# Window attention, convolution and feed-forward on eight cores: border copies by channel part, some of them issued before the band ends

### What does this kernel compute?

```python
V  = conv1x1(ln_c(x), Wv, bv)
QK = conv1x1(ln_c(x), Wqk, bqk)
q, k, v = windows(roll(concat(QK, V), -4))            # 3 heads of 32, 64 pixels a window
out  = roll(softmax(q * 32 ** -0.5 @ k.T + bias + mask) @ v, 4)
conv = depthwise5x5(reflect_pad(V, 2), Wdw) + bdw
x = x + conv1x1(conv + out, Wp, bp)
t = tokens(x)
t = t + qlinear(relu(qlinear(ln_t(t), W1, b1)), W2, b2)   # products in fp8e5, sums in fp16
```

### What does the change do?

The halo buffer is laid out by channel part, each in a region of `area` of its own, and the other buffers of `area` are sorted into these regions. The copies of the first part wait for the values alone and are issued by SyncE and ScalarE within the band's tail; those of the other parts wait for the stores whose buffers they overwrite, told apart by eight semaphores in place of two. The loop over the first two bands is unrolled. The next band's units go in pairs from unit 14 on, before from unit 16. The convolution takes a seventh bank, bank 3, and opens with six own groups ahead of the first halo group in place of five; bank 3 holds the first keys, so its first use waits for their store. VectorE's statistics buffer is one in place of three.

```diff
@@ -35,13 +35,17 @@
 UNITS_CORE = PLAIN * UNITS + UNITS_WRAP
 ROW = C * NB + 1
 PAD = 32
-AREA, KEPT = 9792, 5680
+AREA, KEPT = 10040, 5680
 
 KEY_RUNS = ((1, 2, 6, 2, 4), (0, 0, 2, 2, 8), (0, 0, 2, 0, 2), (1, 2, 6, 0, 2), (0, 6, 8, 0, 8), (1, 2, 6, 4, 8))
 FIRST_ROWS, OUTER, LAST_ROWS = 8, 20, 32
 CHUNK = 24
+PART = CHUNK * NB
+REGION = PART * (WROWS + 1)
 XIN_RING, XN_RING, T_RING = 6, 4, 7
+STORES = 8
 LAG = 2
+SINGLE = 14
 CONSTANTS_AT, PIECE = 12, 6
 STEPS = UN + LAG + 4
 VH = HD + 1
...
@@ -107,25 +111,43 @@
         h16 = [h16_all[:, 384 * k:384 * k + 384].rearrange("p (t c) -> p t c", t=4) for k in range(2)]
         q_s = keep(512)[0:C, :]
 
-        cut = cutter(area, AREA)
...
+
+        cut = region(0)
         p_s = cut(768).rearrange("p (a h j m) -> p a h j m", a=2, h=HEADS, j=2)
         pt_s = cut(768).rearrange("p (i m) -> p i m", i=2 * HEADS)
         o_s = cut(384).rearrange("p (j c) -> p j c", j=4)
+        rowmax, rden = cut(12), cut(12)
+
...
+
+        cut = region(2)
+        t_slots |= {k: flat_tile(cut) for k in (4, 5, 6)}
+        y16 = [cut(768, F16).rearrange("p (j n) -> p j n", j=3)]
+
+        cut = region(3, True)
+        t_slots |= {k: flat_tile(cut) for k in (0, 1)}
+        t_ring = [t_slots[k] for k in range(T_RING)]
+        y16.append(cut(768, F16).rearrange("p (j n) -> p j n", j=3))
         ht = [cut(256, F16)[0:C, :] for _ in range(2)]
-        y16 = [cut(768, F16).rearrange("p (j n) -> p j n", j=3) for _ in range(2)]
         z8 = [cut(384, F8).rearrange("p (j n) -> p j n", j=3) for _ in range(2)]
         o16 = cut(192, F16).rearrange("p (t c) -> p t c", t=4)
-        rowmax, rden = cut(12), cut(12)
-        tc = cut(384).rearrange("p (t c) -> p t c", t=4)
+        tc = flat_tile(cut)
         zt_s = cut(512)[0:C + 1, :]
 
         h8 = [h.rearrange("p t c -> p (t c)").bitcast(F8).rearrange("p (t c b) -> p t c b", t=4, b=2)[:, :, :, 1]
...
         block = ctx.enter_context(nc.Block())
 
         def over_bands(eng, body):
-            with eng.Fori(0, PLAIN - 1) as band:
-                body(band, False, False)
-            body(PLAIN - 1, False, True)
-            body(PLAIN, True, None)
+            for band in range(PLAIN + 1):
+                body(band, band == PLAIN, None if band == PLAIN else band == PLAIN - 1)
 
         def meet(eng, name):
...
@@ -238,7 +258,11 @@
 
         def step_of(u):
 
-            return (u, 0) if u < UN else (UN + (u - UN) // 2, (u - UN) % 2)
+            return (u, 0) if u < SINGLE else (SINGLE + (u - SINGLE) // 2, (u - SINGLE) % 2)
+
+        def last_values_step(nxt):
+
+            return None if nxt is None else step_of(units_of(nxt) - 1)[0] + 3
...
-        CONV_BANKS = 4, 5, 6, 7, 0, 1
-        OPEN = 4
+        CONV_BANKS = 4, 5, 6, 7, 0, 1, 3
+        OPEN = 5
...
-        def copy_borders(eng, w, wrap):
-
-            for k in range(2):
-                eng.wait_ge(s_st[k], 16 * UN // 2)
-            for c0 in range(0, C, CHUNK):
-                for to, of, parts, down, side in halo_copies(w):
-
-                    def copy(row, source, rows):
-                        eng.dma_start(view(area, ROW * row + NB * c0, parts, (ROW, rows), (1, NB * CHUNK), at=to),
-                                      view(v_own, PAD + ROW * source + NB * c0 + side, parts, (ROW, rows), (1, NB * CHUNK),
-                                           at=of)).then_inc(s_halo[c0 // CHUNK], 16)
-                    copy(0, 1 + down, WROWS if wrap and down == 1 else rows_of(wrap))
-                    if wrap and down == 1:
-                        copy(WROWS, 0, 1)
+        def copy_borders(eng, w, chunk, wrap):
+
+            if chunk == 0:
+                eng.wait_ge(s_ve, units_of(wrap))
+            for stored in ((), (9, 10), (11, 12, 13, 14), (15,))[chunk]:
+                eng.wait_ge(s_st[stored % STORES], 16 * UN // STORES)
+            for to, of, parts, down, side in halo_copies(w):
+
+                def copy(row, source, rows):
+                    eng.dma_start(view(area, REGION * chunk + PART * row, parts, (PART, rows), (1, PART), at=to),
+                                  view(v_own, PAD + ROW * source + PART * chunk + side, parts, (ROW, rows), (1, PART), at=of)
+                                  ).then_inc(s_halo[chunk], 16)
+                copy(0, 1 + down, WROWS if wrap and down == 1 else rows_of(wrap))
+                if wrap and down == 1:
+                    copy(WROWS, 0, 1)
...
+            copy_borders(sp, 0, 0, False)
 
             def body(band, wrap, nxt):
-                sp.wait_ge(s_ve, units_of(wrap))
-                copy_borders(sp, 0, wrap)
+                for chunk in range(1, C // CHUNK):
+                    copy_borders(sp, 0, chunk, wrap)
                 sp.wait_ge(s_arrived, 4)
                 sp.sem_clear(counted)
...
+                    if n == last_values_step(nxt):
+                        copy_borders(sp, 0, 0, nxt)
                     if store is not None:
                         sp.wait_ge(s_ob, store + 1)
-                        sp.dma_start(out[band * UN + store], flat(t_ring[store % T_RING])).then_inc(s_st[store % 2], 16)
+                        sp.dma_start(out[band * UN + store], flat(t_ring[store % T_RING])).then_inc(s_st[store % STORES], 16)
             over_bands(sp, body)
...
                 def out_of(g, k, w):
-                    return ps[64 * w:64 * w + 64, CONV_BANKS[g % 6], nb * k:nb * k + nb].rearrange(
+                    return ps[64 * w:64 * w + 64, CONV_BANKS[g % 7], nb * k:nb * k + nb].rearrange(
                         "p (r b) -> p r b", b=NB)
 
                 def from_own(g):
                     c0, n = groups[g]
                     if g == 3:
                         pe.wait_ge(s_o16, UN)
-                    if g >= 6:
-                        pe.wait_ge(s_ce, g - 5)
+                    if g == 6:
+                        pe.wait_ge(s_qk0_e, 1)
+                    if g >= 7:
+                        pe.wait_ge(s_ce, g - 6)
                     for k in range(n):
                         for w in range(2):
                             mm(out_of(g, k, w), conv_own[:, c0 + k, 64 * w:64 * w + 64],
@@ -531,7 +561,8 @@
                     for k in range(n):
                         for w in range(2):
...
+            copy_borders(act, 1, 0, False)
+
             def body(band, wrap, nxt):
-                act.wait_ge(s_ve, units_of(wrap))
-                copy_borders(act, 1, wrap)
+                for chunk in range(1, C // CHUNK):
+                    copy_borders(act, 1, chunk, wrap)
 
                 act.wait_ge(s_qk0, 1)
                 copy(q_s, ps[0:C, qk_bank(0), :], SCALE)
@@ -767,6 +800,8 @@
                         if steps_of(u, nxt):
                             act.wait_ge(s_oa, steps_of(u, nxt))
                         store_values(u, bank, nxt)
+                    if n == last_values_step(nxt):
+                        copy_borders(act, 1, 0, nxt)
```

More of the change, by code:

```diff
@@ L78, in build @@
         table = sb("table", [128, 4, HEADS, 64])
-        stats = sb("stats", [128, 3, 12, 6])
+        stats = sb("stats", [128, 12, 6])
         meanvar = sb("meanvar", [128, 3, 12, 2])
@@ L108, in build, with region, flat_tile @@
         q_s = keep(512)[0:C, :]
-        cut = cutter(area, AREA)
-        xn = [cut(4 * C).rearrange("p (t c) -> p t c", t=4) for _ in range(XN_RING - 1)]
-        xn.append(keep(4 * C).rearrange("p (t c) -> p t c", t=4))
-        t_ring = [cut(4 * C).rearrange("p (t c) -> p t c", t=4) for _ in range(T_RING)]
+        def region(k, last=None):
+            a = k * REGION
+            b = AREA if last else a + REGION
+            return cutter(area[:, a:b], b - a)
+        def flat_tile(cut):
+            return cut(4 * C).rearrange("p (t c) -> p t c", t=4)
+        cut = region(0)
         p_s = cut(768).rearrange("p (a h j m) -> p a h j m", a=2, h=HEADS, j=2)
@@ L116, in build @@
         o_s = cut(384).rearrange("p (j c) -> p j c", j=4)
+        rowmax, rden = cut(12), cut(12)
+        cut = region(1)
+        xn = [flat_tile(cut) for _ in range(XN_RING - 1)]
+        xn.append(flat_tile(keep))
+        t_slots = {k: flat_tile(cut) for k in (2, 3)}
+        cut = region(2)
[5 more added lines that the diff above has]
+        y16.append(cut(768, F16).rearrange("p (j n) -> p j n", j=3))
         ht = [cut(256, F16)[0:C, :] for _ in range(2)]
-        y16 = [cut(768, F16).rearrange("p (j n) -> p j n", j=3) for _ in range(2)]
         z8 = [cut(384, F8).rearrange("p (j n) -> p j n", j=3) for _ in range(2)]
         o16 = cut(192, F16).rearrange("p (t c) -> p t c", t=4)
-        rowmax, rden = cut(12), cut(12)
-        tc = cut(384).rearrange("p (t c) -> p t c", t=4)
+        tc = flat_tile(cut)
         zt_s = cut(512)[0:C + 1, :]
@@ L126, in build @@
               for h in h16]
-        at = [(XN_RING - 1 + T_RING) * 4 * C]
+        at = [2 * REGION]
         def early(n):
@@ L186, in build @@
```

(33 more changed lines are left out.)

### Where does the old version spend its time?

How to read it: one execution, slowest core, us unless ns; L and a number is a source line. 1 busy time by engine, 2 the same in 40 slices (tenths; PEclk the granted TensorE clock), 3 DMA queues, 4 the chain that set the end, 5 groups by cost and what they waited for, 6 DMA issues and landing times. The chain is left out here.

```text
span 960.9 us, 34745 instructions; the slowest of 8 cores (945.6 to 960.9 us)
## 1 busy us (share of the span) xinstructions
PE 790.8 (82%) x13931; PEld 614.1 (64%) x13931; DVE 683.1 (71%) x2384; ACT 609.9 (63%) x1265; POOL 571.1 (59%) x506
## 2 busy tenths in 40 slices
PE   6578889999866888999875988999877777799984
PEld 4457666777655766777654866677655665577762
DVE  4461579999970468999981468999985134578886
ACT  3571378888670177989772067898867005688874
POOL 3230157888870047888882045888886002579997
PEclk9779999999997989999988979999979897889996
DMA  6875211222214421122113321122222520001111
GB/s 169 225 234 124 78 50 37 60 68 69 68 35 105 79 72 52 52 60 68 60 50 90 81 75 52 52 68 60 68 68 64 122 52 18 27 27 52 52 51 50
DMA packets 49316, 70.62 MB, mean 73 GB/s; under 512 B 7360, under 2 KB 46984, under 8 KB 49152
## 3 DMA queue, kind: packets, MB, share of 16 engines
q1 hardware_dynamic: 43681, 61.26, 23.1%
q10 hardware_dynamic: 5472, 7.11, 3.0%
HBM read 41.55 MB, written 12.58 MB: 56 GB/s over the span
## 5 line engine op out<-in xcount | busy, mean ns | idle before, releaser
L678 ACT ACTIVATE kept<-ps 64x256 f32<-64x256 f32 (+3 forms) x384 | 187.9, 489 | 204.1 <-issue 119.8
L678 ACT ACTIVATE area<-ps 128x384 f32<-128x384 f32 (+4 forms) x450 | 221.7, 552 | 100.2 <-PE ps L668 51.6
L1030 POOL TENSOR_TENSOR small<-small,power 128x4 f32<-128x4 f32 (+4 forms) x98 | 136.6, 1394 | 75.7 <-DVE small L845 73.5
L1062 POOL TENSOR_TENSOR area<-area 128x768 f32<-128x768 f32 x64 | 94.1, 1470 | 90.1 <-DVE area L967 89.8
L931 DVE COPY v_own<-ps 128x476 f32<-128x476 f32 (+2 forms) x58 | 37.9, 657 | 129.2 <-PE ps L533 129.2
L1015 DVE TENSOR_SCALAR area<-area,cols 128x512 f16<-128x512 f16 x192 | 112.7, 638 | 2.7 <-ACT area L678 2.3
L1086 POOL CAST area<-area 128x1536 fp8e5<-128x1536 f16 x64 | 96.5, 1508 | 27.2 <-DVE area L1015 27.1
L960 DVE TENSOR_TENSOR area<-ps,table 128x384 f32<-128x384 f32 x144 | 66.1, 504 | 57.3 <-PE ps L497 54.6
L412 PE MATMUL ps<-wv_s,win 97*64 97x96 f32 x1428 | 84.8, 267 | 23.6 <-ACT win L678 20.3
L589 PEld LDWEIGHTS ps<-kept,area 128*64 128x64 f32 x1536 | 69.0, 144 | 43.1 <-issue 39.2
L412 PEld LDWEIGHTS ps<-wv_s,win 97*64 97x64 f32 x1428 | 70.7, 150 | 39.3 <-issue 28.1
(11 more groups left out here) (84 smaller groups left out, 1616.4 us busy)
## 6 DMA issues: line engine op xcount, KB each, us to landing
kept<-in_xr SPq DMA_DIRECT2D x93, 192.0 KB, 2.9
area<-in_xw SPq DMA_DIRECT2D x64, 192.0 KB, 2.6
out<-area SPq DMA_DIRECT2D x64, 192.0 KB, 1.9
conv_own<-in_own SPq DMA_DIRECT2D x16, 384.0 KB, 7.4
area<-v_own SPq DMA_DIRECT2D x40, 102.0 KB
area<-v_own ACTq DMA_DIRECT2D x40, 102.0 KB
conv_halo<-in_halo SPq DMA_DIRECT2D x16, 192.0 KB, 8.3
area<-v_own SPq DMA_DIRECT2D x60, 25.5 KB
```

Source lines behind the costliest of these rows:

```text
L678: return nc.scalar.activation(o, i, ACT.Copy, scale=scale)
L1030: gp.tensor_tensor(small[:, k, 2, lo:hi], small[:, k, 1, lo:hi], power[:, lo:hi], ALU.pow).then_inc(s_rl, 1)
L1062: gp.tensor_tensor(pp, pp, rowmax.unsqueeze(2).broadcast_to([128, 12, 64]), ALU.subtract).then_inc(s_sub, 1)
```

### How fast was the old version?

| | |
|---|---|
| median of 3 runs | 960.84 us (960.55 to 962.6) |
| the profiled execution | 962.68 us, span of its slowest core 960.9 us |
| spans of the eight cores | 945.6 to 960.9 us |
| TensorE busy | 790.8 us (82%) |
| VectorE busy | 683.1 us (71%) |
| ScalarE busy | 609.9 us (63%) |
| GpSimd busy | 571.1 us (59%) |
| DMA moved | 70.62 MB |

### Did it help?

Run time went up by 8.4%.

The changed kernel takes 1042.9 us (median of 4 runs, the lowest 1040.58 us); the ratio to the kernel before is 1.0836 (95% interval 1.0796 to 1.0875), some 80 us slower. The profiled execution took 1040.58 us.

What follows compares the result with a forecast made beforehand. Between bands, a chain of border copies and TensorE was taken to bound the kernel. Stages add 14 + 12 + 17, less some 3 us for shorter tails: 40 us more, 1001 us (984 to 1014 in 8 cases of 10).

Steps and rivals of the forecast that it cites:

- The main cause: Convolution between bands: TensorE's seventh own group, now in bank 3, waits for stored keys behind all ScalarE's remaining copies.
- The first stage: First convolution between bands: ends at 122 us in place of 108 because of the wait for keys, 14 us more.
- The last stage: Last convolution: all 40 copies lie on the chain, ending at 807 to 808 us against 790, 17 us more.
- The middle stages: Two middle convolutions: 9 us more at the slow copy rate, 3 at the first stage's, taken as 6 each.
- less some 3 us for the shorter tails: Band tails: the change takes one step from one band, some 3 us off the sum.
- The way to a faster kernel that it named: Compacted halo: copies issue in about a third of the time, gate opens in time, halo waits vanish: about 945 us.

### Why was the prediction wrong?

It forecast 1001 us (984 to 1014), 40 us slower; the kernel takes 1042.9 us, about 80 us slower. The direction and the main mechanism were right, the sum was half of what came. In what follows, a band is one of a core's four passes over its rows, its tail the last steps of a band, and a stage the convolution between two bands; an own group is 7 channels (6 in the last stage) of matmuls on the core's own values, a halo group the matmuls on the border pixels that DMAs copy in, and the early copies are the first quarter of these, issued before the band ends.

- **The main cause.** The changed convolution takes a seventh PSUM bank, bank 3. Its seventh own group writes this bank, which holds the first keys, and so waits until ScalarE has stored them. ScalarE stores them behind all the border copies that it has still to issue, 21 to 40 of them at 0.8 to 1.0 us each. TensorE stood idle for this 15.2, 13.8, about 14.6 and 27.2 us in the four stages, 70.8 us in all. With the keys stored ahead of the copies, and nothing else moved, the changed kernel took 971.34 us (ratio to before 1.0087 in place of 1.0836, 72 us less); with the bank and its wait put alone into the kernel before, that kernel took 1025.88 us in one execution, 65 us more. The prediction named this wait, and that nothing needed the keys early in the kernel before.
- **The first stage.** Forecast: keys stored at 100.1 us, and then some 22 us, 14 us more in all. In the trace the keys came at 99.4 us, TensorE's convolution ended 21.9 us later, and from the start of the copies to the meeting of the engines the stage took 49.9 us against 34.8: 15.1 us more. Right.
- **The last stage.** Forecast 17 us more, 20.3 us in the trace. All 40 copies lay on the chain, as forecast, and took 38.69 us; behind the keys the convolution took 27.0 us where 25 were forecast.
- **The middle stages.** Forecast 6 us each, the mean of 9 at one issue rate and 3 at another. The 3 does not come out of its own terms: 295 us, 21 copies at 0.78 us, 2 us for the keys and 22 us behind them end at 335 us against 330, 5 us more, so the mean should have been 7. The copies went at the slow rate (21 in 21.63 us), and the convolutions grew by 8.5 and 7.4 us. The forecast was too low by 2.5 and 1.4 us.
- **The step that failed: "less some 3 us for the shorter tails".** The change works off the next band's units, the pieces of its input, in pairs from unit 14 on, before from unit 16. The prediction counted what this takes out of the tail and put at nothing, without a reason, what it adds to the steps before the tail. The bands with their tails grew by 11.7, 12.5 and 5.1 us, 29 us in place of -3: 32 of the 38 us that separate the forecast 40 us from the 77.9 us between the two profiled spans. Most of it arises ahead of the tail, in steps in which attention for the band still runs: the twelfth of the 16 output additions that GpSimd makes in a band came 8.5, 8.3 and 8.6 us later than before, 25.5 us in all. What the prediction did count came about as forecast: the third band, which loses a step, got 3.5 us back in its tail. The tails of the first two bands lose no step and grew by 3.1 and 4.2 us; in them ScalarE issues its seven early copies, which took 6.4 and 6.2 us and held up the last feed-forward chunk. Pairing from unit 16 again, on the kernel with the keys ahead, brought the twelfth additions back to within 0.8 us of before and the ratio from 1.0087 to 0.9948, 13.4 us less; this is a net figure, as half of the 26.7 us that these additions gained was lost behind them, in the third tail and in longer waits of the convolution. The hold-up by the early copies is for the most part time moved: with ScalarE's early copies issued after the tail the ratio was 0.9929 against 0.9948, no difference that is shown, since ScalarE then issues them in the stage instead. The prediction saw that these copies hold up ScalarE, but started its 21 copies at 295 us, 184 us after the first meeting of the engines; in the trace they started 194 us after it.
- **The way to a faster kernel that it named**, copies into the compacted halo issuing in a third of the time, did not come: in the first stage 28 copies took 23.24 us on ScalarE, 21.96 us before.

In a stage of this kernel ScalarE's row is one block of DMA issuing, and what waits behind it is priced by that block. The Trainium skill, page "DMA: Bandwidth & Descriptors", section "Issuing engines are not separate DMA queues", says that starting DMAs on several engines saves only the sequencer's time to initiate them, usually small beside the DMA. Here it was not small: in the first stage the first seven copies, which the first halo group waits for, took ScalarE 5.96 us to issue, all 28 took 23.24 us, and the first halo group began 9.1 us after the first copy's issue.

Why the paired steps take as long as they do was not isolated. The granted clock is lower there, as the view by windows shows from the ninth addition of the first band on, after and then before (us, then the busy time of TensorE, its weight loads, VectorE, ScalarE and GpSimd, granted clock, DMA share, GB/s). From the ninth addition to the next stage it is 0.77 after and 0.93 before, 0.78 with the wait for the keys gone, 0.89 with the pairs put back as well, and 0.89 with the bank and its wait alone in the kernel before. So the low clock goes with the pairing and not with the idle time in the convolution; whether it is a cause of the long steps or an effect is open:

```profile
262.00:310.00 48.00, 33.81 (x400) 26.14 (x400) 33.54 (x141) 28.83 (x64) 30.55 (x26) 0.82 0.16 47
```

```profile
248.00:293.00 45.00, 30.26 (x395) 23.68 (x394) 33.32 (x151) 30.68 (x67) 34.38 (x29) 0.92 0.16 50
```

With the keys stored ahead of the copies, the rest of the change (halo by parts, SyncE's and ScalarE's early copies, seven banks, the unrolled loop) is worth 0.5% once the two costs are out: 0.9948 (0.9911 to 0.9984). How it divides among them was not tried.

### What carries over to other kernels?

Before a buffer is taken over early, look at where its last reader stands in its own engine's program, not only at how long the read takes: 2 us of stores in each stage cost 72 us here, because they stood behind 21 to 39 us of DMA issuing on ScalarE. Put the instruction that frees a shared bank ahead of issues that nobody is blocked on yet. When work is moved from a tail into earlier steps, read whether those steps have room, and price them as well as the tail.

### What did the runs show of the hardware?

ScalarE's DMA issuing and its stores behave differently by their order. Stores that stand behind a block of copies wait for all of it (23.32, 21.25 and 38.77 us by "issue"). Stores that stand ahead of the copies run while these are issued, so an engine that issues DMAs is not always held from its other work: with the keys stored first, four stores (0.59, 0.59, 0.38 and 0.39 us) ran from 309.61 us on while the copies behind them were being issued one by one, the first three each beginning within 0.2 us of the start of a store, and 21 copies were out by 326.38 us, 16.8 us after the first store began, against 21.63 us for the 21 copies of the changed kernel in the same stage. Why one copy takes 0.8 us in one stage and 1.03 us in another was not found. TensorE, after 15.16 us idle, took 1.86, 1.85 and 1.81 us for its next three groups of 28, and 1.05 us for the one after them. The granted clock was 0.50 (1.2 GHz) in the idle time and over these three groups, and 1.00 (2.4 GHz) from the fourth to the end of the convolution.
